# Mixture stages: tokens scattered by expert into blocks in place of every expert over every token

## What was changed

Each mixture stage becomes three stages with barriers between them. Routing normalises every token, picks its two experts, gives each of its two copies a row in a table of 39 blocks of 256 rows, and scatters the rows there by GpSimd's indirect DMA; it also stores the turned tokens. The block stage takes the blocks sorted by expert, gathers each block's rows, turns them, computes its one expert and stores its rows to a second table; three weight buffers are filled by an indirect DMA whose rows lie out of bounds, so that nothing moves, when the buffer holds that expert already. The last stage computes the two shared experts over 512-token chunks with resident weights, gathers each token's two rows, and adds them by their gates. The input weights come laid out by partition, and a table of zeros is written once during attention a. Attention a and b compute what they did. Of the old mixture only the added lines are printed here, and each piece is moved to the left margin.

```diff
+fw13 = din("fw13", [NE * 128, 2 * 8 * HID])
+fw2 = din("fw2", [NE * 128, 4 * D])
...
+xrows = nc.dram_tensor("xrows", [NTL * 256, D], BF16).ap()
+yrows = nc.dram_tensor("yrows", [NTL * 256, D], F32).ap()
+xTs = nc.dram_tensor("xTs", [NCH, 128, 8 * CH], BF16).ap()
...
 if e >= 2:
-    g.wait_ge(prestaged[e % 2], 64 * (e // 2))
-g.dma_start(out=ffw13[e, 0], in_=s1.rearrange("(a p) h -> p a h", p=128)).then_inc(prestaged[e % 2], 16)
-g.dma_start(out=ffw13[e, 1], in_=s3.rearrange("(a p) h -> p a h", p=128)).then_inc(prestaged[e % 2], 16)
-for b in range(2):
-    g.dma_start(out=ffw2[e, b], in_=s2[:, 512 * b:512 * b + 512].rearrange(
-        "(a p) d -> p a d", p=128)).then_inc(prestaged[e % 2], 16)
+    g.wait_ge(prestaged[e % 2], 32 * (e // 2))
+to13, to2, r = (s13b, s2b, 128 * e) if e < NSH else (w13b, w2b, 128 * (e - NSH))
+g.dma_start(out=to13[r:r + 128, :], in_=fw13[128 * e:128 * e + 128, :]).then_inc(prestaged[e % 2], 16)
+g.dma_start(out=to2[r:r + 128, :], in_=fw2[128 * e:128 * e + 128, :]).then_inc(prestaged[e % 2], 16)
...
     g.dma_start(out=wa[:, i, :, :],
                 in_=aw[i].rearrange("(a p) o -> p a o", p=128)).then_inc(ld_aw, 16)
+g.wait_ge(blank_v, 1)
+g.dma_start(out=xrows.rearrange("(a p) d -> p a d", p=128),
+            in_=blank[:, None, :].to_broadcast([128, 2 * NTL, D])).then_inc(st_blank, 16)
+g.wait_ge(st_blank, 16)
...
+def _(y):
+    for i in range(NSH):
+        y.dma_start(out=sw13[:, i].rearrange("p a b h -> p (a b h)"),
+                    in_=s13b[128 * i:128 * i + 128, :]).then_inc(ld_sw, 16)
+        y.dma_start(out=sw2[:, i].rearrange("p a d -> p (a d)"),
+                    in_=s2b[128 * i:128 * i + 128, :]).then_inc(ld_sw, 16)
+    for c in range(NCH):
+        cc = m * NCH + c
+        if c >= 2:
+            y.wait_ge(rx_n_v, cc - 1)
+        y.dma_start(out=rx[c % 2][:, :, :], in_=chunk_rows(X, c)).then_inc(ld_rx[c % 2], 16)
+        if c >= 1:
...
+y.dma_start(out=xTs[c - 1], in_=rT[(c - 1) % 2][:, :, :].rearrange(
+    "p a q -> p (a q)")).then_inc(st_xT[(c - 1) % 2], 16)
...
+@block.tensor
+def _(t):
+    t.wait_ge(ld_rw, 16 * (m + 1))
+
+    def places(c):
...
+t.wait_ge(mask_v, m * NCH + c + 1)
+mk = both[c % 2][:, :, :].rearrange("p a e -> p (a e)")
+t.matmul(pf[b][:, 0:32], before_bf[:], mk, start=True, stop=False, skip_group_check=True)
+for k in range(1, NT):
+    t.matmul(pf[b][:, 8 * k:32], all_bf[:], mk[:, 0:32 - 8 * k],
...
     t.wait_ge(drained[b], n)
+    for dc in range(8):
+        i = t.matmul(pb[b - 6][:, 128 * dc:128 * dc + 128],
+                     rn[(m * NCH + c) % 3][:, j, 128 * dc:128 * dc + 128],
+                     idn_bf[:], start=True, stop=True, is_transpose=True)
+    i.then_inc(filled[b], 1)
+if c:
+    places(c - 1)
...
+def norm(c):
+    cc, x = m * NCH + c, rx[c % 2]
+    v.wait_ge(ld_rx[c % 2], 16 * (cc // 2 + 1))
+    for j in range(NT):
+        v.bn_stats(stats[:, j, 0:6], x[:, j, 0:512])
+        v.bn_stats(stats[:, j, 6:12], x[:, j, 512:1024])
+    v.drain()
+    for j in range(NT):
+        v.bn_aggr(mv[:, j, :], stats[:, j, :])
+    v.drain()
...
+v.tensor_scalar(nw[:, 1, :].bitcast(I32), nw[:, 0, :].bitcast(I32), 1, None,
+                ALU.logical_shift_right)
+v.drain()
+v.tensor_scalar(nw[:, 2, :].bitcast(I32), nw[:, 1, :].bitcast(I32), -1.0, 1597463007.0,
...
+    v.tensor_tensor(nw[:, 1, :], nw[:, 2, :], nw[:, 2, :], ALU.mult)
+    v.drain()
+    v.scalar_tensor_tensor(nw[:, 3, :], nw[:, 1, :], -0.5, nw[:, 0, :], ALU.mult, ALU.mult)
+    v.drain()
+    v.scalar_tensor_tensor(nw[:, 2, :], nw[:, 3, :], 1.5, nw[:, 2, :], ALU.add, ALU.mult)
+    v.drain()
+if c >= 3:
...
+                        ALU.subtract, ALU.mult)
+i.then_inc(rx_n_v, 1)
...
+def choose(c):
+    b, n = fills.at["rl", m, c]
+    v.wait_ge(filled[b], n + 1)
+    lg = pf[b][:, 0:32].rearrange("p (a e) -> p a e", e=NEXP)
+    f, g = first[c % 2], second[c % 2]
+    if c >= 2:
+        v.wait_ge(th_s, m * NCH + c - 1)
+    for k, (val, out) in enumerate(((lg, f), (sc[:, 3], g))):
+        v.tensor_reduce(top[:, 2 * k, :], val, AX.X, ALU.max)
+        v.drain()
...
+v.tensor_tensor(both[c % 2][:, :, :], f[:, :, :], g[:, :, :], ALU.add)
+v.tensor_tensor(gap[c % 2][:, :], top[:, 0, :], top[:, 2, :], ALU.subtract)
+v.drain().then_inc(mask_v, 1)
...
+def places(c):
+    b, n = fills.at["rp", m, c]
+    f, g = first[c % 2], second[c % 2]
+    cnt2, nb2, new, cum, p0, off_b, d, lim = (te[:, k] for k in range(8))
+    v.wait_ge(filled[b], n + 1)
+    v.tensor_tensor(sc[:, 0], pf[b][:, 0:32].rearrange("p (a e) -> p a e", e=NEXP),
+                    eight(cnt[:, :], NT), ALU.add)
+    v.tensor_tensor(cnt2, pf[b][:, 32:40], cnt[:, :], ALU.add).then_inc(drained[b], 1)
...
+v.tensor_tensor(d, off_a[:, :], off_b, ALU.subtract)
+v.tensor_tensor(sc[:, 2], sc[:, 0], eight(off_b, NT), ALU.add)
+v.drain()
+v.tensor_tensor(sc[:, 1], sc[:, 1], eight(d, NT), ALU.mult)
+v.drain()
+v.tensor_tensor(sc[:, 0], sc[:, 1], sc[:, 2], ALU.add)
+v.drain()
...
+v.tensor_tensor(tb[:, 0], tb[:, 0], tb[:, 1], ALU.subtract)
+v.tensor_tensor(d, d, lim, ALU.mult)
+v.drain()
+v.tensor_tensor(tb[:, 0], tb[:, 0], eight(E8, NTL), ALU.mult)
...
+norm(0)
+for c in range(NCH):
+    turned(c)
+    if c:
+        places(c - 1)
+    if c + 1 < NCH:
+        norm(c + 1)
+    choose(c)
+places(NCH - 1)
...
+v.tensor_scalar(row, kind, 128.0, rc[:, CP:CP + 1], ALU.mult, ALU.add)
+v.tensor_tensor(pos[:, 3:NTL], kind[:, 3:NTL], kind[:, 0:NTL - 3], ALU.is_equal)
+v.drain()
+v.tensor_scalar(row, row, 1024.0, None, ALU.add)
+v.drain()
+v.scalar_tensor_tensor(row[:, 3:NTL], pos[:, 3:NTL], FAR, row[:, 3:NTL], ALU.mult, ALU.add)
+v.drain()
+v.tensor_copy(widx[:, :], row)
...
+def send(c, j, k):
+    at = bass.IndirectOffsetOnAxis(ap=slot[:, NT * c + j, k:k + 1], axis=0)
+    i = g.indirect_dma_start(out=xrows[:, :], in_=rn[(m * NCH + c) % 3][:, j, :], in_offset=None,
+                             out_offset=at, bounds_check=far_row, oob_is_err=False)
+    i.then_inc(sent[(m * NCH + c) % 3], 16)
...
+def turn(n_):
+    t.wait_ge(ld_g[n_ % 3], 32 * use(n_ % 3, n_))
+    for h in range(2):
+        b, n = fills.take(("tT", m, n_, h), 6 + h)
+        t.wait_ge(drained[b], n)
...
+i = t.matmul(pb[h][:, 128 * dc:128 * dc + 128],
+             gx[n_ % 3][:, h, 128 * dc:128 * dc + 128],
...
+def up(n_):
+    for h in range(2):
+        b, n = fills.at["tT", m, n_, h]
+        t.wait_ge(drained[b], n + 1)
...
+b, n = fills.take(("tu", m, n_, hc), next_bank())
+t.wait_ge(drained[b], n)
+for w in range(2):
+    for ic in range(8):
+        i = t.matmul(pf[b][:, 256 * w:256 * w + 256],
+                     p13[n_ % 3][:, w, ic, 128 * hc:128 * hc + 128],
+                     gT[n_ % 2][:, ic, :], start=(ic == 0), stop=(ic == 7),
+                     skip_group_check=True)
+i.then_inc(filled[b], 1)
...
+def down(n_):
+    t.wait_ge(tgv, 4 * (c0 + n_ + 1))
+    t.wait_ge(ld_p2[n_ % 3], 16 * use(n_ % 3, n_))
...
+            b, n = fills.take(("td", m, n_, h, dh), next_bank())
+            t.wait_ge(drained[b], n)
+            for hc in range(4):
+                i = t.matmul(pf[b][:, 0:512], tH[n_ % 2][:, hc, 128 * h:128 * h + 128],
+                             p2[n_ % 3][:, hc, 512 * dh:512 * dh + 512],
+                             start=(hc == 0), stop=(hc == 3))
+            i.then_inc(filled[b], 1)
+
+turn(0)
+turn(1)
+up(0)
+for n_ in range(NTL):
+    if n_ + 2 < NTL:
+        turn(n_ + 2)
+    if n_ + 1 < NTL:
+        up(n_ + 1)
+    down(n_)
+end_stage(t, ends + 1)
...
+def up(n_):
+    for hc in range(4):
+        k = 4 * (c0 + n_) + hc
+        b, n = fills.at["tu", m, n_, hc]
+        s.wait_ge(filled[b], n + 1)
+        if k >= 2:
+            s.wait_ge(tgv, k - 1)
+        s.activation(tA[hc % 2][:, :], pf[b][:, 0:256], AF.Silu).then_inc(silu_s, 1)
+
...
+def down(n_):
+    if n_ >= 2:
+        v.wait_ge(put[n_ % 2], 32 * (m * len(range(n_ % 2, NTL, 2)) + n_ // 2))
+    for h in range(2):
+        b, n = fills.at["td", m, n_, h, 1]
+        v.wait_ge(filled[b], n + 1)
+        v.tensor_copy(to[n_ % 2][:, h, 512:1024], pf[b][:, 0:512]).then_inc(drained[b], 1)
+
...
+def load13(n_):
+    g.indirect_dma_start(
+        out=p13[n_ % 3][:, :, :, :].rearrange("p a b h -> p (a b h)"), out_offset=None,
+        in_=w13b[:, :], in_offset=bass.IndirectOffsetOnAxis(ap=widx[:, n_:n_ + 1], axis=0),
+        bounds_check=far_w, oob_is_err=False).then_inc(ld_p13[n_ % 3], 16)
+
...
+def loadx(n_):
+    for h in range(2):
+        g.indirect_dma_start(
+            out=gx[n_ % 3][:, h, :], out_offset=None, in_=xrows[:, :],
+            in_offset=bass.IndirectOffsetOnAxis(ap=gidx[:, n_, h:h + 1], axis=0),
+            bounds_check=far_row, oob_is_err=False).then_inc(ld_g[n_ % 3], 16)
...
+def store(n_, h):
+    at = bass.IndirectOffsetOnAxis(ap=gidx[:, n_, h:h + 1], axis=0)
+    i = g.indirect_dma_start(out=yrows[:, :], in_=to[n_ % 2][:, h, :], in_offset=None,
```

(210 more changed lines are left out.)

586 lines of the change are left out of this document (379 added, 207 removed).

## The program it belongs to

```python
def _L0_ffn_ref(x, router_w, router_b, routed_w1, routed_w3, routed_w2, shared_w1, shared_w3, shared_w2):
    def _expert(xf, w1, w3, w2):
        return jax.nn.silu(xf @ w1) * (xf @ w3) @ w2      # 1024 -> 512 -> 1024
    logits = xf @ router_w + router_b                      # 8 experts
    topk_vals, topk_idx = jax.lax.top_k(logits, 2)
    sparse = jnp.full_like(logits, -jnp.inf)
    sparse = sparse.at[jnp.arange(T)[:, None], topk_idx].set(topk_vals)
    gates = jax.nn.softmax(sparse, axis=-1)
    routed = jax.vmap(_expert, in_axes=(None, 0, 0, 0))(xf, routed_w1, routed_w3, routed_w2)
    routed_out = jnp.einsum('etd,te->td', routed, gates)
    shared_out = jax.vmap(_expert, in_axes=(None, 0, 0, 0))(xf, shared_w1, shared_w3, shared_w2).sum(axis=0)
    return (routed_out + shared_out).reshape(B, S, D)
...
x = x + attn_a(_layernorm(x))     # blocks of 64 and 8 global tokens
x = x + ffn(_layernorm(x))
x = x + attn_b(_layernorm(x))     # causal, with slopes
x = x + ffn(_layernorm(x))        # the same weights again
```

## Baseline

| what | us |
|---|---|
| time, median of 3 (7864.82 to 7867.45) | 7865.37 |
| span of the profiled execution, slowest of 8 cores | 7878.9 |
| PE busy in it | 6084.2 (77%) |
| DVE busy | 2380.9 (30%) |
| ACT busy | 1665.2 (21%) |
| up products of the mixture stages, L817, 10240 matmuls | 1219.1 + 1210.3 |
| down products of the mixture stages, L832, 5120 matmuls | 1146.7, and 190.6 idle before them |
| DMA moved | 689.42 MB, mean 88 GB/s |

### Its profile

One profiled execution on the slowest core, in us unless ns is written; L12 is line 12 of the kernel. 1 busy time (PEld: TensorE's weight loads), 2 busy tenths in 40 slices (PEclk: granted clock), 3 DMA queues, 4 the chain that ended last, 5 costly groups with the idle time before them and its releaser, 6 DMA issues.

```text
span 7878.9 us, 95781 instructions; the slowest of 8 cores (7825.3 to 7878.9 us)
## 1 busy us (share of the span) xinstructions
PE 6084.2 (77%) x32824; PEld 2808.1 (36%) x32824; DVE 2380.9 (30%) x5754; ACT 1665.2 (21%) x2861; POOL 381.0 (5%) x702
## 2 busy tenths in 40 slices
PE   0089899878878887898557777778768987898888
PEld 0044344433333433343223333333333433343333
DVE  0033333333322332233154443332232232223222
ACT  0011111111100110011024566557720110011010
POOL 1000000000000000000000000000000000000000
PEclk9977766779999999999757777778889999999999
DMA  9800000013434344433401000000024334334433
GB/s 119 107 22 22 22 22 22 24 60 109 150 130 147 123 147 139 150 118 145 107 1 44 21 3 23 22 22 12 1 97 139 129 144 142 131 131 142 144 139 128
DMA packets 167323, 689.42 MB, mean 88 GB/s; under 512 B 14512, under 2 KB 45360, under 8 KB 125904
## 3 DMA queue, kind: packets, MB, share of 16 engines
q0 software_dynamic: 132880, 548.84, 23.1%
q1 hardware_dynamic: 33984, 134.48, 5.2%
HBM read 661.59 MB, written 98.60 MB: 96 GB/s over the span
## 4 chain that ended last, share of the span: by engine, by line
PE 67%; DMA 11%; DVE 6%; issue 5%; another core or an unknown queue 5%; ACT 4%; DVEq 1%; ACTq 0%; SPq 0%; POOLq 0%
PE pf L817 28%; PE pf L832 8%; DMA f_w2s<-ffw 7%; PE pf L287 5%; PE pf L1073 5%; ACT b_PT L1260 4%; PE pf L1089 4%; PE pf L300 3%; DMA xf<-Xa 3%; PE pf L498 1%; PE pf L441 1%; PE pb L272 1%; DVE xn L245 1%; PE pf L445 1%
## 5 line engine op out<-in xcount | busy, mean ns | idle before, releaser
L832 PE MATMUL pf<-f_w2s,f_H1G 128*128 128x512 bf16 x5120 | 1146.7, 381 | 190.6 <-DMA f_w2s<-ffw 172.0
L817 PE MATMUL pf<-xnT,f_w1s 128*128 128x512 bf16 x5120 | 1219.1, 381 | 1.9 <-DVE f_GT L922 1.9
L817 PE MATMUL pf<-xnT,f_w3s 128*128 128x512 bf16 x5120 | 1210.3, 379 | 0.0
L1260 ACT ACTIVATE b_PT<-pf,alibi_sb 128x512 bf16<-128x512 f32 (+2 forms) x1657 | 987.1, 677 | 429.7 <-PE pf L1073 250.5
L832 PEld LDWEIGHTS pf<-f_w2s,f_H1G 128*128 128x128 bf16 x5120 | 485.0, 98 | 852.3 <-issue 314.9
L1089 PE MATMUL pf<-b_Vaug,b_PT 128*128 128x65 bf16 x5565 | 495.4, 209 | 359.0 <-ACT b_PT L1260 294.9
L986 ACT ACTIVATE f_sA<-pf 128x512 bf16<-128x512 f32 x640 | 382.7, 598 | 1816.2 <-PE pf L817 1816.1
L817 PEld LDWEIGHTS pf<-xnT,f_w3s 128*128 128x128 bf16 x5120 | 501.3, 98 | 605.0 <-issue 1.6
L817 PEld LDWEIGHTS pf<-xnT,f_w1s 128*128 128x128 bf16 x5120 | 492.4, 98 | 607.3 <-issue 41.6
L1073 PE MATMUL pf<-b_QT,b_Kz 128*128 128x512 bf16 (+2 forms) x1657 | 702.0, 460 | 1.7 <-DVE b_Vaug L1207 1.3
L941 DVE SCALAR_TENSOR_TENSOR f_t<-pf,f_sA 128x512 bf16<-128x512 f32 x512 | 354.4, 692 | 1079.4 <-PE pf L817 1079.4
(11 more groups left out here) (182 smaller groups left out, 4555.5 us busy)
## 6 DMA issues: line engine op xcount, KB each, us to landing
f_w1s<-ffw POOLq DMA_DIRECT2D x160, 1024.0 KB, 6.2
f_w3s<-ffw POOLq DMA_DIRECT2D x160, 1024.0 KB, 8.3
f_w2s<-ffw POOLq DMA_DIRECT2D x320, 512.0 KB, 3.6
Xa<-xout SPq DMA_DIRECT2D x16, 2048.0 KB, 9.7
xf<-Xa SPq DMA_DIRECT2D x16, 2048.0 KB, 18.9
xf<-x SPq DMA_DIRECT2D x8, 2048.0 KB, 16.3
ffw<-f_w POOLq DMA_DIRECT2D x16, 1024.0 KB, 42.7
Xb<-xout SPq DMA_DIRECT2D x8, 2048.0 KB, 15.2
```

Source lines behind the costliest of these rows:

```text
L817: i = t.matmul(pf[b][:, 0:CH], w[:, pos % 2, ic, 128 * hc:128 * hc + 128], xnT[c % 2][:, ic, :], start=(ic == 0), stop=(ic == 7))
L832: i = t.matmul(pf[banks[j]][:, 0:512], H1G[:, e, hc, 128 * j:128 * j + 128], w2s[:, pos % 2, hc, :], start=(pos == 0 and hc == 0), stop=(p ...
L1260: s.activation(PT[u % 4][:, 0:qc], pf[b][:, 0:qc], AF.Exp, bias=alibi_sb[:, col:col + 1]).then_inc(drained[b], 1)
```

## Measured

The edit saved 24.6% of the run time.

| | before | after |
|---|---|---|
| median, us | 7866.41 (4 executions, 7864.82 to 7873.49) | 5981.96 (4 executions, 5896.02 to 6036.92) |
| ratio, 95% interval | | 0.7539 (0.7478 to 0.76) |
| span of the profiled execution, slowest core | 7878.9 | 5995.8 |

The change made the kernel faster by a quarter; the forecast was 6300 us, 5850 to 6750.

The account below looks back on a forecast made before the run. TensorE was taken to bound the mixture stages. Each mixture falls from 2075 to 1320 us, and the first stretch saves 60: 7865 - 1510 - 60, about 6300 us, 8 times in 10 between 5850 and 6750.

Parts of the forecast that it names:

- The main cause: Mixture stages: TensorE bounds them, and removing zero-gate products helps take one mixture from 2075 to 1320 us.
- The block stage was put too long, 600 us: Block stage: 600 us taken, above its products, because loads at expert changes would outrun the transfer rate.
- 477 us of products: Block stage: 39 blocks of 256 rows at 12.2 us each for up, down and transposes.
- expert changes will outrun it: Block stage: loading each expert's 3 MB at a change would exceed the full transfer rate, near 350 GB/s.
- the estimate of full use, 350 GB/s: Block stage: full DMA rate, estimated from 136 GB/s at a share of 0.38 in the old mixture stages.
- The worry itself: Block stage: weight loads at expert changes would exceed a full transfer rate near 350 GB/s; stage taken as 600 us.
- The last stage was put at 420 us: Last stage: shared experts need 334 us of products, and waiting for two-deep gathers makes it 420 us.
- Routing was put at 300 us: Routing stage: VectorE-bound chunks of about 28 us, shared weights queued ahead of the first x, and a tail: 300 us.
- 28 us of VectorE per chunk: Routing, per chunk: eight statistics of 0.68 us, some sixty small operations of about 0.24 us, and the scaling.
- the allowance for it and for the tail: Routing: 6 MB of shared weights queued ahead of the first x, and a tail, included in the 300 us.
- The first stretch was to save 60 us: First stretch of 394 us, bound by DMA at share 0.94: some 60 us saved by long contiguous rows.
- long contiguous rows should save: First stretch: loading in long contiguous rows should shorten the DMA-bound 394 us by some 60 us.

## Looking back

### Why the prediction was right, and where its terms were off

**The main cause held.** The forecast said that TensorE bounds the mixture and that the change removes products whose gate is zero. TensorE's busy time in the first mixture fell from 1756 to 826 us, 930 of the 998 us by which that mixture got shorter. The dense kernel with only 4 of the 10 experts left, and only their weights loaded, took 5707 us against 7862 to 7894 of the kernel before, so leaving six experts out is worth the whole gain without any routing. Loading weights only once per mixture, with all products kept, took 7645 us, 220 us less than before: traffic alone is worth little beside the 1900 to 1970 gained. The step from 7866 to 5896 to 5967 us is therefore the removal of zero-gate products, some 2000 us of it (16 chunks x 6 experts x 20.9 us), less what the new machinery costs beyond the waits that it removes.

**The machinery costs about 200 us net.** The changed kernel is 190 to 260 us slower than the dense one with four experts. On core 4 its mixtures take 1094 and 1082 us against 1016 and 1005, some 155 us more; the rest lies in the other cores, whose stages were longer (on core 7 the first routing took 271 us against 256, and the first block stage 522 against 482). In one execution the cores' spans ran from 5864 to 6035 us though all had granted clocks of 0.80, so the slowest core's time varies by itself; the cause is open. The traces place the cost: routing is 256 and 253 us per mixture, with TensorE busy for 46, and 39 blocks at 11.34 us are 442 us where two dense routed experts over 8 chunks would be 334 (16 x 20.9). In return the standstills of the old chunks, 123 us for normalised x and 120 us for gates per mixture, are gone from the products' stages; the wait for normalised rows has moved into routing, where it is 160 us. How this net cost divides between padding to 39 blocks, transposes and routing was not tried by itself.

**The block stage was put too long, 600 us; it took 482 and 474.** The forecast had 477 us of products and 123 more for transfers; the step that failed is "expert changes will outrun it", that is, that the loads of 3 MB at each change of expert would keep TensorE waiting. The blocks took 442 us, and apart from them TensorE waited 44 us for the first three gathers, before anything was there to hide them; no product waited for weights. The mean demand (132 MB in 442 us is 299 GB/s) lay under the estimate of full use, 350 GB/s. That three buffers, filled while blocks that load nothing were computed, spread the bursts is the likely reason, but fewer buffers were not tried. In one stretch TensorE was busy for 264 of 267 us while DMA ran at a share of 0.98 and 332 GB/s. The worry itself was close to true: with weights loaded for every block that has an expert, 38 MB more per mixture, the stage took 560 and 566 us and waited for its stores.

**The last stage was put at 420 us and took 356 and 355.** The forecast had 334 us of products and the rest for waits on gathers that are buffered two deep; the products were busy 334 us, and the waits hardly reached them. The gathers do arrive late (VectorE waited 39.2 us for them in the first mixture), but TensorE's products went on into the six free banks; it waited 13.5 us for its first input and 3.5 us for VectorE.

**Routing was put at 300 us and took 256 and 253.** The forecast's 28 us of VectorE per chunk was read rightly: chunks follow each other every 27.1 us, with VectorE busy 180 us of the stage. The first x takes 29 us; the allowance for it and for the tail was too large.

**The first stretch was to save 60 us and saved 11 (371 to 360).** The step that failed is "long contiguous rows should save", which was given without a measured number. The DMA share is 1.00 in both, at 120 and 126 GB/s, though the longest piece of a row went from 512 to 8192 elements. The row lengths were not what held it. The two rates count the bf16 bytes that land; by the sizes of the weights I estimate 80 MB of float32 read and 31 MB written in these 360 us, about 310 GB/s in all, near the 332 GB/s that the block stage reached at a share of 0.98. So the amount of bytes may be what holds it; that was not tried. The Trainium skill (DMA: Bandwidth & Descriptors, Specifications) puts the smallest transfer for line rate at 512 B; the old rows, 1 KB when written, were above that, and the trace agrees that longer ones bring little.

Together the three stages are 1320 us predicted against 1094 and 1082 per mixture, which is why 6300 us lies above the measured time though inside its range. All three stages were put too long, and the 49 us that the first stretch did not save went the other way and hid a part of that.

### What to carry to other kernels

Where a dense mixture keeps the matrix engine busy, first count the products that a zero gate discards: their time can be read as busy time and removed almost one for one, and weight traffic that hides under the products is worth little (220 of 7866 us here). When rows are scattered and gathered instead, compare the mean bytes per block time with the best rate that the trace has; here 299 GB/s of demand under a best rate of 332 left TensorE in the lead with three buffers, and 38 MB more per mixture took it away, so loads of what a buffer already holds should be skipped. A dense kernel with fewer experts is a cheap way to see what the routing machinery costs before building it.

### What the hardware showed that was not expected

- One core moved 332 GB/s at a DMA share of 0.98 for 267 us while TensorE was busy for 264 of them at a granted clock of 1.00. The Trainium skill (DMA: Bandwidth & Descriptors, Specifications) gives about 358 GB/s as a core's limit to device memory; the trace comes within 8% of it.
- Routing ran at a granted clock of 0.50, the lower level of 1.2 GHz, with TensorE busy 45.6 of 256 us. The first block's 64 up products took 8.83 us, the second block's 6.99, so the set after routing lost about 2 us, and the block stage as a whole ran at 0.96.
- The indirect DMAs cost GpSimd about 1.0 us each (1031 ns for a gather of 128 rows), six of them per block of 11.34 us; on core 4 only the gathers of the first three blocks held a block up.
- Loading the weights only once brought other transfers in faster too, at a DMA share that fell from 0.39 to 0.10: x landed in 13.5 us instead of 18.9 (medians), and TensorE's wait for normalised x fell by some 26 us in the first mixture and 10 in the second, beside 66 and 87 us for the down weights.
- Cores that do the same number of products at the same granted clock took 482 us (core 4) and 522 us (core 7) for the first block stage; 25.7 us of the difference are standstills of the up products that the profile puts down to nothing, and 12 us the first gathers.
